# Expert tiles of a mixture of experts are weighted and added into the output by the scatter itself

## The edit

The scatter of each expert tile goes straight into the output and adds (`compute_op=ALU.add`). The output holds the residual with the shared expert by then: GpSimd stores `h_all` into it at the end of the routing phase. Each tile is multiplied by its rows' probabilities first, by ScalarE; the two probabilities of a token travel in two more columns of its row in `x_scratch`, and GpSimd picks one by `choice`. Two tiles can hold the same token, so each scatter waits until the one before has landed. `combine_phase` and `y_scratch` are gone. Rows of padding go to 128 rows behind the output.

At the borders: the first transposes of the routing phase wait for no constants, the weights' first loads are issued ahead of the constants, the first two gathers are issued in the routing phase, and the last two weight matrices are split in quarters in the first eight steps of the expert loop.

```diff
+            sp.dma_start(rw_in[:], router_w.rearrange("(k p) e -> p k e", p=P)).then_inc(rw_in_done, 16)
+            for m, (_, _, src) in enumerate(MATS[:2]):
+                sp.dma_start(parts(m)[0], src.rearrange("(k p) n -> p k n", p=P)).then_inc(w_in[m % 2], 16)
...
+            g.wait_ge(sel_done, 1)
+            g.dma_start(xn_rows[:, :, DM:DM + 2], w_pair[:]).then_inc(x_out, 16)
...
-            g.wait_ge(x_out, 16 * CH)
-            g.wait_ge(place_done, 2)
+            g.wait_ge(x_out, 16 * (CH + 1))
+            g.wait_ge(place_done, 4)
+            for i in range(2):
+                g.indirect_dma_start(out=xin[i], out_offset=None, in_=x_dram,
+                                     in_offset=bass.IndirectOffsetOnAxis(ap=fetch_i[:, i:i + 1], axis=0)
+                                     ).then_inc(x_in[i], 16)
             g.dma_start(shared_place[:].rearrange("p (e f) -> p e f", e=NE),
                          b1_all.unsqueeze(0).to_broadcast([P, NE, FF])).then_inc(b1_in, 16)
+            out_rows = out[0:TOK, :].rearrange("(n p) d -> p n d", p=P)
+            for n in range(CH):
+                g.wait_ge(h_v, 2 * n + 2)
+                if n == 1:
+                    g.dma_start(out[TOK:, :], h_all[:, 0, :]).then_inc(h_out, 16)
+                g.dma_start(out_rows[:, 4 * n:4 * n + 4, :], h_all[:, 4 * n:4 * n + 4, :]).then_inc(h_out, 16)
             g.wait_ge(b1_in, 16)
...
-            act.wait_ge(const_in, 16 * 9)
+            act.wait_ge(rw_in_done, 16)
             act.copy(rw_hi[:], rw_in[:]).then_inc(rw_s, 1)
             x_high_half(0)
             for h in range(1, HALVES):
                 x_high_half(h)
+                if h == 1:
+                    act.wait_ge(const_in, 16 * 8)
                 logits_out(h - 1)
...
             output(act, CH - 1)
-            weights_high(2 * NE)
-            weights_high(2 * NE + 1)
...
-            weights_low(2 * NE)
             add_to_h(CH - 1)
-            weights_low(2 * NE + 1)
...
-            pe.wait_ge(const_in, 16 * 9)
-            pe.wait_ge(rw_s, 2)
             turn_half(0)
             turn_half(1)
+            pe.wait_ge(rw_s, 2)
...
-                if i >= 2:
-                    g.wait_ge(xt_ps, i - 1)
-                g.indirect_dma_start(out=xin[i % 2][:], out_offset=None, in_=x_dram,
+                g.wait_ge(xt_ps, i - 1)
+                g.wait_ge(w_ready, i - 1)
+                g.indirect_dma_start(out=xin[i % 2], out_offset=None, in_=x_dram,
                                      in_offset=bass.IndirectOffsetOnAxis(ap=fetch_i[:, i:i + 1], axis=0)
                                      ).then_inc(x_in[i % 2], 16)
 
+            def weight(i):
+
+                g.wait_ge(x_in[i % 2], 16 * (i // 2 + 1))
+                g.tensor_tensor(w_one[:, i, :], xin[i % 2][:, DM:DM + 2], choice[:, i, :], ALU.mult).then_inc(w_first, 1)
+                g.wait_ge(w_first, i + 1)
+                g.tensor_tensor(w_slot[:, i:i + 1], w_one[:, i, 0:1], w_one[:, i, 1:2], ALU.add).then_inc(w_ready, 1)
+
             def place(i):
+
                 g.wait_ge(y_v, i + 1)
-                g.indirect_dma_start(out=y_dram, out_offset=bass.IndirectOffsetOnAxis(ap=place_i[:, i:i + 1], axis=0),
-                                     in_=yo[i % 2][:], in_offset=None).then_inc(y_out[i % 2], 16)
+                if i == 0:
+                    g.wait_ge(h_out, 16 * 5)
+                else:
+                    g.wait_ge(y_out[(i - 1) % 2], 16 * ((i - 1) // 2 + 1))
+                g.indirect_dma_start(out=out, out_offset=bass.IndirectOffsetOnAxis(ap=place_i[:, i:i + 1], axis=0),
+                                     in_=yo[i % 2][:], in_offset=None, compute_op=ALU.add).then_inc(y_out[i % 2], 16)
 
             for i in range(SLOT_TILES + 6):
-                if i < SLOT_TILES:
+                if 2 <= i < SLOT_TILES + 2:
+                    weight(i - 2)
+                if 2 <= i < SLOT_TILES:
                     fetch(i)
                 if i >= 6:
                     place(i - 6)
...
-                wait_reuse(pe, y_v, i - 1)
+                wait_reuse(pe, y_sum, i - 1)
...
-            in_pairs_by_expert(pe, step)
+            in_pairs_by_expert(pe, step, lambda: pe.wait_ge(w7_lo, 8))
...
+                if isinstance(i, int) and 1 <= i <= 8:
+                    m, c = (i - 1) // 4, (i - 1) % 4
+                    act.wait_ge(w_in[m], 16 * (NE + 1))
+                    raw, hi, _ = quarter(m, c)
+                    act.copy(hi, raw).then_inc(w7_hi, 1)
+                if i >= 2:
+                    act.wait_ge(y_sum, i - 1)
+                    act.wait_ge(w_ready, i - 1)
+                    act.activation(yo[par][:], yo[par][:], ACT.Copy, scale=w_slot[:, i - 2:i - 1]).then_inc(y_v, 1)
...
-                    v.tensor_tensor(yo[par][:], ps[:, 4 + par, 0:DM], yo[par][:], ALU.add).then_inc(y_v, 1)
+                    v.tensor_tensor(yo[par][:], ps[:, 4 + par, 0:DM], yo[par][:], ALU.add).then_inc(y_sum, 1)
+                if isinstance(i, int) and 1 <= i <= 8:
+                    v.wait_ge(w7_hi, i)
+                    raw, hi, lo = quarter((i - 1) // 4, (i - 1) % 4)
+                    v.tensor_tensor(lo, raw, hi.bitcast(F32), ALU.subtract).then_inc(w7_lo, 1)
...
-def combine_phase(nc, h_all, y_dram, w_top, out):
...
-    x_dram = nc.dram_tensor("x_scratch", (TOK, DM), F32, kind="Internal").ap()
-    y_dram = nc.dram_tensor("y_scratch", (2 * TOK + SLOT_TILES * P, DM), F32, kind="Internal").ap()
+    x_dram = nc.dram_tensor("x_scratch", (TOK, ROW), F32, kind="Internal").ap()
...
-    empty_row = 2 * TOK + np.arange(SLOT_TILES)[None] * P + np.arange(P)[:, None]
+    empty_row = np.repeat(TOK + np.arange(P)[:, None], SLOT_TILES, 1)
...
-    out = nc.dram_tensor("out", (NB, SEQ, DM), F32, kind="ExternalOutput").ap()
+    out = nc.dram_tensor("out", (TOK + P, DM), F32, kind="ExternalOutput").ap()
```

More of the change, by code:

```diff
@@ L26 @@
 AHEAD = 2
+ROW = DM + 2
 LOG2E = 1.0 / math.log(2.0)
@@ L1109, in shared_and_routing_phase @@
 def shared_and_routing_phase(nc, h_all, x_dram, router_w, router_b, sw1, sw2, sb1_t, sb2_t, idn, tri_b,
-                             rank8, tile_no, lanes_h, pair_code, w1_all, w2_all, w1, w2, stats, fetch_i, place_i, w_top, step_code,
-                             shared_place, b1_all):
+                             rank8, tile_no, lanes_h, pair_code, w1_all, w2_all, w1, w2, stats, fetch_i, place_i, choice, step_code,
+                             shared_place, b1_all, wst, w_in, spare, xin, x_in, h_out, out):
     CH = 4
@@ L1147, in shared_and_routing_phase @@
         x_lo = sb("ro_x_lo", [P, KC, 512], F32R)
-        wst = [sb(f"ro_wst{i}", [P, KC * FF]) for i in range(2)]
         gl = [sb(f"ro_gelu{i}", [P, 512]) for i in range(2)]
@@ L1154, in shared_and_routing_phase @@
         S3 = [P, TILES, NE]
-        spare = sb("ro_spare", [P, 6 * TILES * NE + SLOT_TILES * NE])
         pr, a3, b3, c3, oh1, oh2 = (spare[:, i * TILES * NE:(i + 1) * TILES * NE].rearrange("p (n e) -> p n e", e=NE)
@@ L1183, in shared_and_routing_phase @@
         const_in = sem("ro_const_in")
-        w_in = [sem(f"ro_w_in{i}") for i in range(2)]
+        rw_in_done = sem("ro_rw_in")
         w_hi_done = sem("ro_w_hi_done")
@@ L1201, in shared_and_routing_phase @@
         sel_done = sem("ro_sel_done")
+        w_pair = sb("ro_w_pair", [P, TILES, 2])
         rank_ps = sem("ro_rank_ps")
@@ L1239, in _ @@
         def _(sp):
-            for dst, src in ((tri[:], tri_b), (rk[:], rank8.unsqueeze(0).to_broadcast([P, NE])),
+            sp.dma_start(rw_in[:], router_w.rearrange("(k p) e -> p k e", p=P)).then_inc(rw_in_done, 16)
+            for m, (_, _, src) in enumerate(MATS[:2]):
+                sp.dma_start(parts(m)[0], src.rearrange("(k p) n -> p k n", p=P)).then_inc(w_in[m % 2], 16)
+            for dst, src in ((rb[:], router_b.unsqueeze(1)), (tri[:], tri_b), (rk[:], rank8.unsqueeze(0).to_broadcast([P, NE])),
                              (tno[:], tile_no.unsqueeze(0).to_broadcast([P, SLOT_TILES])),
-                             (rw_in[:], router_w.rearrange("(k p) e -> p k e", p=P)),
-                             (rb[:], router_b.unsqueeze(1)), (b1c[:], sb1_t), (b2c[:], sb2_t),
+                             (b1c[:], sb1_t), (b2c[:], sb2_t),
                              (lanes[:], lanes_h.unsqueeze(0).to_broadcast([P, P])), (code_in[:], pair_code)):
@@ L1246, in _ @@
             for m, (_, _, src) in enumerate(MATS):
-                if m >= 2:
-                    sp.wait_ge(w_lo_done, m - 1)
+                if m < 2:
+                    continue
+                sp.wait_ge(w_lo_done, m - 1)
                 sp.dma_start(parts(m)[0], src.rearrange("(k p) n -> p k n", p=P)).then_inc(w_in[m % 2], 16)
@@ L1258, in _ @@
                 g.tensor_tensor(rstd[:, tiles], vare[:, tiles], mhalf[:, tiles], ALU.pow).then_inc(rstd_done, 1)
-            xn_rows = x_dram.rearrange("(p n) d -> p n d", n=TILES)
+            xn_rows = x_dram.rearrange("(n p) d -> p n d", p=P)
```

(84 more changed lines are left out.)

## The program it belongs to

```python
h = s4d_kernel(x, ...)                     # (8, 256, 256): 2048 tokens of 256
h = h + attention(layernorm(h), ...)
h = h + ffn(layernorm(h), ...)             # the change is in this line

def ffn(hidden, router_w, router_b, sw1, sb1, sw2, sb2, rw1, rb1, rw2, rb2):
    flat = hidden.reshape(T, 256)
    probs = softmax(flat @ router_w + router_b)            # E = 8
    topk_probs, topk_idx = top_k(probs, 2)
    weights = zeros_like(probs).at[arange(T)[:, None], topk_idx].add(topk_probs)
    shared = gelu(flat @ sw1 + sb1) @ sw2 + sb2
    h1 = gelu(einsum('td,edh->teh', flat, rw1) + rb1)      # 512 wide
    expert_out = einsum('teh,ehd->ted', h1, rw2) + rb2
    return shared + einsum('ted,te->td', expert_out, weights)
```

## Where the time went without the edit

| | us |
|---|---|
| median of three runs | 648.07 |
| profiled execution, its own time | 652.64 |
| its span | 650.9 |
| TensorE busy (PE) | 487.6 (75%) |
| VectorE busy (DVE) | 448.5 (69%) |
| ScalarE busy (ACT) | 251.1 (39%) |
| GpSimd busy (POOL) | 268.3 (41%) |

### One profiled run, no edit

One profiled execution on the slowest core, in us unless ns is written; L12 is line 12 of the kernel. 1 busy time (PEld: TensorE's weight loads), 2 busy tenths in 40 slices (PEclk: granted clock), 3 DMA queues, 4 the chain that ended last, 5 costly groups with the idle time before them and its releaser, 6 DMA issues. The chain is left out here.

```text
span 650.9 us, 12294 instructions
## 1 busy us (share of the span) xinstructions
PE 487.6 (75%) x4016; PEld 373.0 (57%) x4031; DVE 448.5 (69%) x876; ACT 251.1 (39%) x472; POOL 268.3 (41%) x286
## 2 busy tenths in 40 slices
PE   0524575388999999999998286687839999999910
PEld 0423564255767676676755165465628888888800
DVE  7899958683958667595851377975627777777717
ACT  1312233126254462626435066166714434444400
POOL 0299965635425252543513213210024555555310
PEclk9856775689999999999999788778959999999975
DMA  5300002202020201202020231146532222222129
GB/s 126 100 1 1 0 0 78 56 9 65 1 67 1 65 21 43 64 0 64 0 65 1 72 136 60 32 130 246 153 119 65 81 73 81 73 81 72 50 81 330
DMA packets 29372, 44.99 MB, mean 69 GB/s; under 512 B 4833, under 2 KB 20961, under 8 KB 28833
## 3 DMA queue, kind: packets, MB, share of 16 engines
q1 hardware_dynamic: 22704, 26.03, 14.9%
q0 software_dynamic: 4464, 14.42, 6.5%
q10 hardware_dynamic: 2176, 4.19, 1.8%
HBM read 26.94 MB, written 9.31 MB: 56 GB/s over the span
## 5 line engine op out<-in xcount | busy, mean ns | idle before, releaser
L794 DVE TENSOR_REDUCE at_cm<-psum 128x2 f32<-128x512 f32 (+1 forms) x96 | 60.3, 681 | 48.6 <-remote 47.6
L683 POOL TENSOR_SCALAR_AFFINE_SELECT at_pt<-at_pt 128x512 f32<-128x512 f32 x64 | 42.8, 680 | 59.5 <-ACT at_pt L718 57.3
L718 ACT ACTIVATE at_pt<-psum 128x512 f32<-128x512 f32 x96 | 56.0, 601 | 18.6 <-PE psum L1005 16.0
L1748 POOL DMA_INDIRECT ex_xin<-x_scratch,fetch_i x39 | 37.8, 970 | 57.3 <-SPq L1659 38.0
L1799 PE MATMUL ex_ps<-w_all,ex_h_hi 128*128 x156 | 59.3, 414 | 0.4 <-issue 0.4
L1754 POOL DMA_INDIRECT y_scratch<-ex_y,place_i x39 | 38.4, 986 | 50.2 <-DVE ex_y L1877 50.2
L666 POOL TENSOR_TENSOR at_m<-at_qk,at_rope 128x256 f32<-128x256 f32 x32 | 33.3, 1063 | 54.4 <-DVE at_qk L802 54.4
L462 PE MATMUL psum<-s_a_re,s_zc 128*32 128x64 f32 x512 | 25.3, 297 | 40.2 <-DVE s_a_re L334 24.1
L1782 PE MATMUL ex_ps<-w_all,ex_x_hi 128*128 x156 | 50.6, 406 | 0.8 <-DVE ex_x_lo L1852 0.8
L1835 ACT CAST ex_h_hi<-ex_ps 128x512 fp32r<-128x512 f32 x39 | 22.9, 587 | 73.0 <-PE ex_ps L1789 73.0
L1862 DVE TENSOR_TENSOR ex_hb<-ex_ps,shared_place 128x512 f32<-128x512 f32 x39 | 27.0, 692 | 28.7 <-PE ex_ps L1789 16.0
(11 more groups left out here) (281 smaller groups left out, 1413.0 us busy)
## 6 DMA issues: line engine op xcount, KB each, us to landing
ro_wst<-in_rw SPq DMA_DIRECT2D x16, 512.0 KB, 3.7
at_km<-at_ka SPq DMA_DIRECT2D x32, 128.0 KB, 2.6
at_qm<-at_qc SPq DMA_DIRECT2D x32, 128.0 KB, 2.5
co_y<-y_scratch ACTq DMA_DIRECT2D x8, 512.0 KB, 7.4
x_scratch<-shared_place POOLq DMA_DIRECT2D x4, 512.0 KB, 3.0
shared_place<-in_b_all POOLq DMA_DIRECT2D x1, 2048.0 KB, 8.1
out<-h_all SPq DMA_DIRECT2D x8, 256.0 KB, 5.6
s_c_re<-in_x_t SPq DMA_DIRECT2D x2, 512.0 KB, 7.2
```

The costliest lines, as they stand in the source:

```text
L683: g.affine_select(out=d, in_=d, compare_op=ALU.is_ge, fill=0.0, base=0, pattern=[[0, 4], [1, P]], channel_multiplier=-1).then_inc(msk_g, 1)
L718: act.activation(pt[n % 2][:, c * 512:(c + 1) * 512], ps[:, SCORE + u % 4, :], ACT.Exp, scale=1.0 / math.sqrt(HS)).then_inc(ex_a, 1)
L794: v.tensor_reduce(dst, ps[:, SCORE + u % 4].rearrange("p (h k) -> p h k", h=4 if c == 0 else 2), AX_X, ALU.max).then_inc(mx_v, 1)
L1748: g.indirect_dma_start(out=xin[i % 2][:], out_offset=None, in_=x_dram, in_offset=bass.IndirectOffsetOnAxis(ap=fetch_i[:, i:i + 1], axis=0) ...
```

## Forecast, written ahead of the run

TensorE was taken as the expert loop's limit before, the chain of waiting scatters after, at 3.9 us per period. Minus 24, 8 and 4 gave 612 us; plus 21 for the chain gave 633 us, range 610 to 658.

## Timing with the edit

New time over old: 1.0469, so slower.

The kernel after takes 678.92 us (median of 4 runs, 677.72 to 680.26) against 647.93 us before: a ratio of 1.0469, 95% interval 1.0434 to 1.0503, so slower by 4.7%. The forecast was 633 us. The profiled execution has a span of 678.5 us against 650.9.

A forecast was written before the change was run, and what follows sets the result against it.

The forecast's parts named there:

- The chain of landings becomes the limit of the loop: Expert loop: each scatter waits until the one before has landed, leaving the loop no room; plus 21 us over 38 periods.
- the sum: Whole kernel: minus 24, minus 8 and minus 4 give 612 us; plus 21 in the expert loop gives 633 us.
- the way to the other side: Expert loop: adding scatter lands after 3.6 us or more, period 4.6 to 4.7, loop loses about 50, 660 us; slower: 0.21.
- One link of the chain is 0.99 us of issue, 2.4 us of landing and 0.5 us for the addition, so 3.9 us for one period: Expert loop: 3.4 us for a plain scatter, 2.9 us landing with the addition; period 3.9 us, 0.55 over before.
- The addition costs half a microsecond: Expert loop: reading the destination makes the landing 2.9 us, taken between a scatter's 2.4 and a gather's at most 3.6.
- The 29.3 us behind the last scatter shrink to 5: End of kernel: combination goes, one scatter's issue and landing and the closing remain, say 5 us: minus 24.
- Minus 4 where the routing phase begins: First border: transposes wait for the normalisation alone, no longer for the last small load; logits still need constants: minus 4 us.
- minus 8 where the expert loop begins: Border to the experts: gathers issued earlier, TensorE starts near 475 instead of 481.4, less low clock: minus 8 us.
- TensorE's first matmuls of the loop run less long at the low clock: Start of the expert loop: less idle time ahead shortens the low clock; counted within the minus 8 us there.
- The weights split in the loop cost one short stall: Expert loop: ScalarE and VectorE have room for scaling and quarters of weights, which cost one short stall; no size given.

## Review

### Why the prediction was wrong

The main cause: every scatter adds into the output and therefore has to wait until the one before has landed, and an adding scatter takes 3.8 us to land where a plain one takes 2.4. With 0.75 to 0.8 us until the next one starts, the 38 periods of the expert loop, from one scatter to the next, went from 3.34 to 4.62 us, plus 48.4 us, while everything else together gained 20.8. With the wait taken away by giving each (token, choice) pair a row of its own in a scratch tensor, and GpSimd relieved of two small operations per tile, the kernel took 640.6 us; with that wait and the same relief 683.0. With the wait and the relief kept and only the addition left out it took 641.6. So neither the wait nor the addition does it alone: it takes both. The kernel before took 653.3 us beside these runs. Behind this limit stands a second one: with the wait taken away and nothing else, GpSimd's own work held the period at 4.16 us and the kernel took 658.3.

Point by point:

- *The chain of landings becomes the limit of the loop.* Right as a mechanism: it was in the sum, at 21 us, and as the way to the other side, with about 50 us for the loop, 660 us in all and a chance of 0.21.
- *One link of the chain is 0.99 us of issue, 2.4 us of landing and 0.5 us for the addition, so 3.9 us for one period.* This step failed: the period is 4.62 us. Three terms of it were off. The landing is counted from the issue's start, so the 0.99 us of issue were counted twice. The addition brings 1.4 us (3.8 against 2.4) and not 0.5. And the restart, from a landing to the next scatter's start, stood at nothing and takes 0.75 to 0.8 us. Minus 1.0, plus 0.9 and plus 0.8 leave the 0.7 us by which the period was too short; over 38 periods that is 27 of the 46 us by which the forecast missed. For a plain scatter the two errors in the link nearly cancel: 3.4 us were taken, 3.15 are measured.
- *The addition costs half a microsecond.* It was put between two bounds, the plain scatter's landing of 2.4 us and at most 3.6 us for a gather. The gather reads from DRAM and writes to SBUF, and its 3.6 us were counted from the end of the issue, the scatter's 2.4 from its start. Nothing in the trace before had an adding DMA, and a value between the two was a guess.
- *The way to the other side, a period of 4.6 to 4.7 us.* The period came, but by luck: it was made of 0.99 us of issue and a landing of 3.6 us or more behind it, where the runs show 3.8 us with the issue inside and the restart. Its loop was priced well, at about 50 us for 48.4. Its total of 660 us was 19 us too low for the other terms, below.
- *GpSimd was left out of the sum.* It issues gather and scatter and now picks the probabilities with two small operations, of which one waits for the other. From a scatter's start to the next gather's start 2.9 us pass with them and 1.9 without. Without the wait for landings that queue takes 4.16 us for a tile by itself: that kernel took 658.3 us with those operations on GpSimd and 640.6 with them on ScalarE. In the kernel as it is they cost nothing, since the landing comes last: with the operations moved to ScalarE the time was 683.0 us (1.0486 of the kernel before, where the kernel after has 1.0469).
- *The 29.3 us behind the last scatter shrink to 5, one scatter's issue and landing and the closing.* The direction is right, the size is not: 10.4 remain, so 19 us were gained and not 24. The landing takes 3.8 us, and 6.5 us of closing follow in which no engine has a record. That gap was there before too: the last scatter started at 621.57, landed 2.4 us later, and the combination's first load was issued at 630.83, 6.9 us on. It had been booked as the combination's. Here the forecast missed by 5 us.
- *Minus 4 where the routing phase begins, since its first transposes wait for no constants, and minus 8 where the expert loop begins, since gathers and weights are ready.* Wrong by most of it, 7.6 of the 12 us: TensorE begins the expert loop 4.4 us earlier, 2.1 of which the attention before it brought in that execution. The first transposes do come 8.0 us earlier. But in the routing phase ScalarE's casts of the expert weights, 8.5 us ahead at the tenth, are 1.1 us ahead at the eleventh, which waits 7.1 us for its load. ScalarE's timeline after, and then before:

```profile
439.04 1.05 ACT L1328 CAST w_all<-wst 128x1024 fp32r<-128x1024 f32 x1
449.62 1.04 ACT L1328 CAST w_all<-wst 128x1024 fp32r<-128x1024 f32 x1 [7.11 <-DMA wst<-in_rw]
```

```profile
447.54 1.04 ACT L1315 CAST w_all<-ro_wst 128x1024 fp32r<-128x1024 f32 x1 [3.41 <-DMA ro_wst<-in_rw]
450.71 1.04 ACT L1315 CAST w_all<-ro_wst 128x1024 fp32r<-128x1024 f32 x1
```

  In that stretch GpSimd loads the 2 MB of biases and now stores the first part of the residual as well; the bias load lands after 10.9 us where it took 8.1. That these two collide with the weights is read from the trace, and no run isolates it.

  Where the expert loop begins, VectorE ends its last addition at 472.54, GpSimd issues the last store of the residual at 472.83, and the expert phase begins only at 477.00. In the kernel before, it began 0.3 us behind VectorE's last operation. In the kernel after and in all four kernels made from it, it begins 4.15 to 4.17 us after the start of that last store's issue. So with the store that this design puts at the end of the phase, all engines wait some 4 us there; that the store causes it is not shown, as no run moves it.
- *TensorE's first matmuls of the loop run less long at the low clock.* Wrong: they ran longer. The granted clock stayed at 0.50 for 10 us after TensorE's first transpose of the loop, up to about 487.0, where before it rose after 7 us, at about 488.5. Of the 4.4 us of head start 1.8 are left at the first scatter, so 2.6 us more of the miss lie here; the other thing that is new in this stretch, ScalarE's scaling, takes 0.5 us of them. The last 3 us of the miss are no step of the sum: the profiled execution before is that much slower than the median before.
- *The weights split in the loop cost one short stall.* One stall it is, and in the kernel after it is hidden. VectorE ends the last quarter at 516.68, TensorE starts the next tile at 518.06 after 3.15 us of idle time and then has a granted clock of 0.53 up to 521. But the scatters around it start 4.83 us apart, hardly more than the others, as the landings set the pace. It shows once they don't: in the kernel without the wait and with the relief, two scatters start 9.42 us apart there instead of 3.44, 6.0 us once.

```profile
516.27 0.41 DVE L1930 TENSOR_TENSOR w_all<-wst,w_all 128x256 fp32r<-128x256 f32 x1
...
518.06 1.15 PE L1821 MATMUL ex_ps<-w_all,ex_x_hi 128*128 x2 [3.15 <-issue]
...
519.43 1.05 PE L1821 MATMUL ex_ps<-w_all,ex_x_hi 128*128 x2
```

With the wait gone and GpSimd relieved the kernel was 1.8% faster than before (ratio 0.9816, 0.9747 to 0.9886), with the expert results not reaching the output. About that much this design could have won, with the stall of 6 us still in it.

### What to carry to other kernels

Transfers that may overlap need not show their landing time, and in a chain where each waits for the one before, one link takes landing plus restart. Before chaining them, set landing plus restart (here 3.8 + 0.75 us with an addition, 2.4 + 0.75 without) against the period of the loop (3.43 us). Count the landing from the start of the issue, once. Where an accumulating DMA has to wait for the one before, its landing time is the first thing to measure: a plain one's says too little. And when a wait is taken away, look at the queue of the engine that did the waiting: here it was itself only 0.5 us from being the limit.

### What the runs showed of the hardware

- An indirect scatter of 128 rows of 1 KB lands 2.4 us after its issue starts, with an addition into DRAM 3.8 us (medians), whether or not scatters share rows. The issue shows as 0.99 and 1.60 us. From a landing to the start of the next scatter on GpSimd 0.75 to 0.8 us pass. The Trainium skill, in DMA: Bandwidth & Descriptors, section Anatomy of one DMA, says that most of a small DMA's fixed time of about 2 us is the confirmation that the last byte has landed. The plain scatter's 2.4 us agree with that size; which part of them is the confirmation no run here shows.
- Adding scatters to different rows that don't wait for each other held TensorE's pace of 3.44 us for a tile. Where the trace resolves their landing (3.8 us, in the kernel with GpSimd's extra work) it is longer than that, so at this rate it acts as latency and not as a limit of throughput.
- The Trainium skill, in DMA: Bandwidth & Descriptors, section Rules for kernel authors, says that an accumulating DMA must not run beside another access of the same bytes, since additions can be lost, and that one has to wait for the earlier DMA's semaphore. The kernel after follows that. No run here dropped the wait on shared rows, so whether additions are lost is not shown here.
- After the last scatter has landed the kernel takes 6.5 us more to end with no engine busy (668.15 + 3.8 to 678.5). With a plain scatter at the end it is 6.7 us (634.23 + 2.4 to 643.3). Before, 6.9 us passed from the last scatter's landing to the next phase's first instruction (621.57 + 2.4 to 630.83).
